# A macaron layer stack on 8 cores: order of the steps beside four MoE rounds, two waits, and a gate's sigmoid

## The chip, the cores and the metric

One Trainium2 chip, 8 cores, every core with the same program on its own 2 of the 16 sequences (256 tokens by 128 channels, float32). The metric is the device time of the slowest core in microseconds, the median over runs of the whole program.

## The reference

```python
x = x + 0.5 * ffn(layernorm(x))            # LoRA-folded linear layer
x = x + mixer(layernorm(x))                # gated recurrence, then attention, 16 heads
x = x + 0.5 * ffn(layernorm(x))
x = x + 0.5 * moe(layernorm(x))            # 8 heads, 8 experts, causal attention
x = x + gla(layernorm(x))                  # recurrence with decay, gated output
x = x + 0.5 * moe(layernorm(x))

# inside gla
gk = log_sigmoid(x @ Wg1 @ Wg2 + bg2) / 16
S = exp(gk_t)[..., None] * S + k_t[..., None] * v_t[..., None, :]
o_t = einsum('bhdv,bhd->bhv', S, q_t) * SCALE
o = o * rsqrt(mean(o * o) + EPS) * g_norm_w
o = (o * (g * sigmoid(g))) @ Wo            # g = x @ Wg
```

## The kernel before

Each core holds its two sequences in SBUF from the first load to the last store. The program has a first part (FFN, both recurrences, the attention of sequence 0) and then four MoE rounds, `r` = 0 to 3: MoE 1 of sequences 0 and 1, MoE 2 of sequences 0 and 1. Beside each round goes a stage of the other sequence, spread over the round by hand: in round 0 the attention of the mixer for sequence 1, its end and its FFN; in rounds 1 and 2 the GLA stage of sequence 0 and of sequence 1; in round 3 nothing. The "following" stage is the next round's front: layer norm, gates, queries and keys.

Every engine runs its own instruction list in program order, and the lists meet at semaphores only. A stage is a generator for each engine; it yields the place at which its next step is due, and `Beside.until(place)` issues all steps due up to there. Nothing moves at run time: a step that waits holds everything behind it on its engine.

The places of a round are: 0 the start; 1 to 8 after expert block 0 to 7 on TensorE, after select 0 to 7 on VectorE, after the exps of MoE head 0 to 7 on ScalarE; 9 to 16 after blocks and selects 8 to 15, and after ScalarE's scaled copy of the transposed probabilities of head 0 to 7; 17 after the weighing (line 1155); 18 to 33 after output groups 0 to 15. In round 0 the lists say 101 for place 1, and so on. The part up to place 17 is called the head of a round below.

On TensorE (`moe_tensor`) the head issues the score rows of two MoE heads (lines 1100, 1102), two expert blocks of three matmuls each (1117 to 1119), and so on four times; then eight times three transposes of a head's probabilities (1143) and one expert block; then the weighing, then 16 groups of expert outputs (1169). Block `j` waits until VectorE's select `j - 2` has emptied its bank (1277). On VectorE (`moe_vector`) the head has the row maxima of two heads (1289), two selects, four times, then eight selects; behind the weighing two multiplies by the coefficients (1314) and the 16 "picks" (1322), two groups ahead of TensorE at most. ScalarE exps each MoE head (1210). The coefficients (1305, 1306) are transposed on TensorE (1134), copied by ScalarE (1226), written to DRAM and loaded again by the SP queue (1257, 1262).

The attention beside round 0 (`attention_tensor`, `attention_scalar`, 16 heads): pair `p` is the scores of heads `2p` and `2p + 1` (793) and the weighing of an earlier group (809); there are two banks for scores, so pair `p` waits for the exps (853) of all heads before `2p` at line 790. ScalarE's exp of head `h` has its own place in the list.

The GLA stage: norm, low-rank gate, queries, keys (1372 to 1374), decay input and values (1377, 427); VectorE splits the values (444); four chunks, each two products (465) and two scans (476); GpSimd multiplies the states by the queries (485), TensorE sums them (495); ScalarE makes the decay (635). Then the output is transposed, its mean square and root are made, and GpSimd multiplies it by the gate. The gate's sigmoid is exp(-g) on ScalarE, plus one on GpSimd (1469), a reciprocal on VectorE (1498).

```python
def until(self, point):
    while self.at is not None and self.at <= point + self.base:
        self.at = next(self.steps, None)
```

## Time and profile before

| | us |
|---|---|
| median of 3 runs (300.15 to 303.11) | 300.76 |
| the profiled execution | 301.71 |
| its span, slowest core (core 1) | 299.9 |
| spans of the eight cores | 295.8 to 299.9 |
| TensorE busy | 262.8 (88%) |
| VectorE busy | 213.0 (71%) |
| ScalarE busy | 124.9 (42%) |
| GpSimd busy | 56.6 (19%) |

The table is from the page of the profiled execution and its times. The span runs from the first to the last instruction of a core; the execution's time has launch and end around it, 1.8 us here. PE is TensorE, PEld its weight load, DVE VectorE, ACT ScalarE, POOL GpSimd. L1117 is line 1117 of the kernel. Round 0 starts near 84 us, rounds 1, 2 and 3 at 143, 200 and 256.6.

### The profile page before, as it was taken

The numbers are of one execution on the slowest core, as the hardware profiler recorded it, in microseconds if no ns is written. First come the engines' busy times: TensorE is split into PE (matmuls) and PEld (weight loads), VectorE is DVE, ScalarE is ACT, GpSimd is POOL, SyncE is SP. The second block draws the span as 40 slices with busy tenths as digits, with TensorE's granted clock in tenths as the row PEclk, the third lists the DMA queues.
The fourth block names the chain that finished last, engine by engine and source line by source line (L and its number), as shares of the span: only waits on it lengthen the run. The fifth ranks groups of instructions, "written<-read, shape, count | busy, mean of one in ns | idle before, by whom it ended". The sixth has DMA issues, their size and how long they took to land.

```text
span 299.9 us, 5130 instructions; the slowest of 8 cores (295.8 to 299.9 us)
## 1 busy us (share of the span) xinstructions
PE 262.8 (88%) x1933; PEld 202.0 (67%) x1933; DVE 213.0 (71%) x532; ACT 124.9 (42%) x356; POOL 56.6 (19%) x57
## 2 busy tenths in 40 slices
PE   8888799997989996979998698799887779998796
PEld 6566685455845565969667377795664669776696
DVE  2649969938576465386869977678798966885673
ACT  2155276821778950013478311316951113575000
POOL 4313016962000000020002521100035220000000
PEclk9899999999999998699999979999999999999799
DMA  7994000000019130000091200006502000094000
GB/s 151 328 323 177 2 0 0 3 2 0 0 46 214 30 71 0 2 0 0 15 248 29 70 0 0 2 0 147 140 5 71 0 0 2 28 238 95 15 2 17
DMA packets 7433, 18.57 MB, mean 62 GB/s; under 512 B 944, under 2 KB 4464, under 8 KB 7152
## 3 DMA queue, kind: packets, MB, share of 16 engines
q1 hardware_dynamic: 7408, 18.24, 23.3%
q8 instruction: 15, 0.25, 0.3%
q14 instruction: 10, 0.08, 0.1%
HBM read 17.81 MB, written 0.43 MB: 61 GB/s over the span
## 4 chain that ended last, share of the span: by engine, by line
PE 55%; DVE 26%; issue 7%; ACT 4%; POOL 4%; DMA 2%; POOLq 0%; SPq 0%; DVEq 0%; ACTq 0%
PE bank L1169 15%; PE bank L191 5%; DVE all_states L476 5%; PE bank L1117 4%; DVE mixer_vaug L1277 4%; PE bank L809 3%; PE bank L1119 3%; PE bank L1118 3%; PE bank L1155 2%; DVE all_turned_place L1322 2%; PE bank L793 2%; DMA moe_coefs<-coefs_out 2%; PE bank L1102 2%; PE bank L1100 2%; PE bank L1143 2%
## 5 line engine op out<-in xcount | busy, mean ns | idle before, releaser
L1277 DVE COPY_PREDICATED mixer_vaug<-moe_onehot,bank 128x512 f32<-128x512 uint32 x64 | 45.3, 729 | 15.4 <-PE bank L1119 15.3
L1169 PE MATMUL bank<-all_pack_moe_o,all_turned_place 128*128 128x128 f32 x352 | 47.9, 288 | 6.6 <-DVE all_turned_place L1322 6.4
L1169 PEld LDWEIGHTS bank<-all_pack_moe_o,all_turned_place 128*128 128x128 f32 x352 | 44.5, 202 | 8.6 <-issue 7.2
L191 PE MATMUL bank<-all_clock_rows 128*128 128x256 bf16 x275 | 39.1, 291 | 1.1 <-POOL all_clock_rows L239 1.1
L1322 DVE TENSOR_TENSOR all_turned_place<-moe_masks,mixer_probs 128x512 f32<-128x512 bf16 x44 | 30.6, 715 | 11.2 <-PE bank L1169 10.9
L1117 PE MATMUL bank<-all_experts_high,moe_n_high 128*128 128x512 f32 x64 | 30.6, 478 | 4.0 <-DVE mixer_vaug L1277 4.0
L191 PEld LDWEIGHTS bank<-all_clock_rows 128*128 128x128 bf16 x275 | 27.1, 104 | 9.7 <-issue 2.9
L1210 ACT ACTIVATE mixer_probs<-mixer_probs,moe_minus_max 128x128 f32<-128x128 f32 x64 | 28.3, 443 | 6.1 <-DVE moe_minus_max L1289 6.0
L1219 ACT ACTIVATE all_turned_place<-bank,moe_top_gate 128x256 f32<-128x256 f32 x64 | 23.4, 418 | 11.6 <-PE bank L1143 11.4
L476 DVE TENSOR_TENSOR_SCAN all_states<-all_decay,all_states 128x256 f32<-128x256 f32 x32 | 27.5, 900 | 0.0
L174 POOL TENSOR_TENSOR all_rstd<-all_var_eps,all_minus_half 128x2 f32<-128x2 f32 x12 | 8.4, 700 | 93.5 <-DVE all_var_eps L169 93.4
L1119 PE MATMUL bank<-all_experts_high,moe_n_low 128*128 128x512 f32 x64 | 25.3, 395 | 0.0
L1118 PE MATMUL bank<-all_low_moe_v,moe_n_high 128*128 128x512 f32 x64 | 25.1, 391 | 0.0
L1169 PE MATMUL bank<-all_pack_moe_o,moe_picked 128*128 128x128 f32 x160 | 23.2, 292 | 1.4 <-DVE moe_picked L1322 1.1
L1169 PEld LDWEIGHTS bank<-all_pack_moe_o,moe_picked 128*128 128x128 f32 x160 | 21.2, 206 | 2.3 <-DVE moe_picked L1322 2.3
L485 POOL TENSOR_TENSOR all_prod<-all_states,all_qT 128x1024 f32<-128x1024 f32 x6 | 14.2, 2373 | 30.3 <-DVE all_states L476 30.3
L1289 DVE CUSTOM_DVE_ANT_0 mixer_probs<-bank,all_pack_moe_masks 128x128 f32<-128x128 f32 x64 | 19.0, 355 | 1.0 <-PE bank L1102 0.6
L1117 PEld LDWEIGHTS bank<-all_experts_high,moe_n_high 128*128 128x128 f32 x64 | 12.0, 188 | 11.4 <-DVE mixer_vaug L1277 8.1
L1143 PE MATMUL bank<-all_pack_ffn,mixer_probs 128*128 128x128 f32 x96 | 16.2, 278 | 1.8 <-ACT mixer_probs L1210 1.8
L1322 DVE TENSOR_TENSOR moe_picked<-moe_masks,mixer_probs 128x512 f32<-128x512 bf16 x20 | 15.0, 750 | 2.2 <-PE bank L1169 1.5
L1143 PEld LDWEIGHTS bank<-all_pack_ffn,mixer_probs 128*128 128x128 f32 x96 | 11.3, 140 | 7.5 <-ACT mixer_probs L1210 2.6
L1155 PE MATMUL bank<-all_turned_place,mixer_vaug 128*64 128x256 f32 (+1 forms) x128 | 13.0, 363 | 2.9 <-DVE mixer_vaug L1277 2.5
(212 smaller groups left out, 440.1 us busy)
## 6 DMA issues: line engine op xcount, KB each, us to landing
moe_masks<-masks_out SPq DMA_DIRECT2D x32, 256.0 KB, 6.6
all_pack_moe_v<-in_moe_v SPq DMA_DIRECT2D x1, 2048.0 KB, 17.1
all_pack_moe_o<-in_moe_o SPq DMA_DIRECT2D x1, 2048.0 KB, 21.8
moe_coefs<-coefs_out SPq DMA_DIRECT2D x8, 256.0 KB, 4.7
all_pack_mix_back<-in_mix_back SPq DMA_DIRECT2D x1, 640.0 KB, 9.0
all_pack_moe_front<-in_moe_front SPq DMA_DIRECT2D x1, 608.0 KB, 11.0
all_pack_mix_front<-in_mix_front SPq DMA_DIRECT2D x1, 581.5 KB, 7.4
all_pack_gla<-in_gla SPq DMA_DIRECT2D x1, 520.5 KB, 22.3
```

The source lines that it names most:

```text
L191: pe.matmul(k.bank[bank][:, T:2 * T], k.clock_rows[:, 0:P], k.clock_rows[:], start=fresh, stop=True, skip_group_check=True)
L476: dve.tensor_tensor_scan(s.M[:, e, :], s.decay[:, n, :], s.kv[:, e, :], 0.0, ALU.mult, ALU.add).then_inc(s.scan_done, 1)
L1117: pe.matmul(out, high, k.experts_high[:, e, :], start=True, stop=False)
L1118: pe.matmul(out, high, k.experts_low[:, e, :], start=False, stop=False)
L1119: pe.matmul(out, low, k.experts_high[:, e, :], start=False, stop=True).then_inc(s.experts_ready, 1)
L1143: ins = pe.transpose(s_banks[h % 2][:, b * P:(b + 1) * P], s.probs[:, h, b * P:(b + 1) * P], w["ident"])
L1169: ins = pe.matmul(acc[:, t * C:(t + 1) * C], s.picked[g % 3][:, j, t * P:(t + 1) * P], w["moe_o"][:, p, e + j, :], start=(g == 0 and j == ...
L1210: ins = act.activation(s.probs[:, h, at], s.probs[:, h, at], ACT.Exp, scale=-1.0, bias=s.minus_max[:, h, t:t + 1], accum_out=s.sums[:, t * ...
L1219: ins = act.activation(s.probsT[:, h, at], s_banks[h % 2][:, at], ACT.Copy, scale=s.top_gate[:, t * EH + h:t * EH + h + 1])
L1277: dve.copy_predicated(s.values[:, t, :, :], s.onehot[:, t, :, e:e + 1].bitcast(U32).broadcast_to([P, EH, EK]), e_banks[j % 2][:, :].rearra ...
L1289: ins = dve.tensor_tensor_reduce(s.probs[:, h, at], s_banks[h % 3][:, at], k.w["mask_rows"][:, at], -1.0, -MASKED, ALU.add, ALU.min, s.min ...
L1322: dve.tensor_tensor(s.picked[g % 3], s.masks[:, p, e:e + 2, :], s.oT[:, p, :].unsqueeze(1).broadcast_to([P, 2, T]), ALU.mult).then_inc(s.p ...
```

## The change

- Every list of places but the first part's changes: GLA steps go forward by half a place to three places (`GLA_AT`; ScalarE's root and last copy by eight and nine; GpSimd's last product goes back by five, with nothing between), attention pairs and exps of round 0 by up to two, its end and FFN by one to three, the next front by one to two (ScalarE's by three). The half places 2.5, 4.5 and 6.5 (and 0.5) are new: between the score rows or maxima of two heads and the first of their blocks or selects.
- The transposes of heads 0 and 1 wait for the maxima of heads 6 and 7, which free their banks, and for the exp of their own head, instead of for the exps of heads 6 and 7. Later transposes wait for the exp of their head too.
- The coefficients are transposed after block 10 instead of 11 (`COEFS_AT`), and made on VectorE after select 9 instead of 8. TensorE's own wait for the last exp goes.
- The sigmoid is exp(-ln(1 + exp(-g))) on ScalarE, four instructions with two waits of the engine on itself; GpSimd's add and VectorE's reciprocal go, and with them a place of VectorE's list.

In `GLA_AT` the entries are, in order, for TensorE: norm transposes; low rank, queries, keys; decay input and values; four value chunks; gate; two state sums; output transposes; gated transposes; projection. ScalarE: norm copy; low-rank copy; decay input and value copy; key and query copies; log; decay; gate; output copy; square; root; last copy.

```diff
 END = 1000
 
 
-GLA_AT = {"tensor": (3, 5, 6, 7, 8, 9, 11, 12, 14, 17, 18, 22, 23), "scalar": (3, 3, 5, 6, 6, 7, 12, 20, 20, 27, 30),
-          "pool": (2, 8, 13, 13, 14, 14, 14), "vector": (0, 1, 6, 8, 10, 12, 13, 16, 20, 22, 24)}
+GLA_AT = {"tensor": (2.5, 4, 5, 6.5, 7, 9, 10, 11, 13, 16, 17, 20, 21), "scalar": (2, 3, 4, 5, 6, 7, 11, 17, 17, 19, 21),
+          "pool": (0, 7, 12, 12, 12, 13, 19), "vector": (0, 0.5, 5, 6.5, 8, 10, 11, 18, 19, 23)}
 
 
 FRONT_STEPS = 15
@@ -72,11 +72,11 @@
 A_END_AT = {"tensor": (36, 37, 38), "scalar": (37,), "vector": (36, 38)}
 A_FFN_AT = {"tensor": (39, 40), "scalar": (39,), "vector": (38, 39, 40)}
 A_FRONT_AT = {"tensor": (41, 42, 43, 44), "scalar": (41, 42, 43, 44), "vector": (40, 41, 44, 44, 44)}
-B_ATTENTION_AT = {"tensor": (44, 44, 101, 101, 103, 103, 105, 105, 107, 107, 109, 109, 110, 110, 111, 111, 112, 112, 113, 113),
-                  "scalar": (44, 44, 101, 102, 103, 104, 105, 106, 107, 108, 109, 109, 110, 110, 111, 111, 113)}
-END_AT = {"tensor": (115, 116, 117), "scalar": (116,), "vector": (115, 117)}
-FFN_AT = {"tensor": (120, 122), "scalar": (120,), "pool": (117, 119), "vector": (117, 119, 122)}
-FRONT_AT = {"tensor": (25, 26, 26, 27), "scalar": (31, 32, 32, 32), "pool": (20, 20), "vector": (25, 25, 30, 32, 33)}
+B_ATTENTION_AT = {"tensor": (44, 44, 101, 101, 103, 103, 104, 104, 105, 105, 107, 107, 108, 108, 109, 109, 110, 110, 112, 112),
+                  "scalar": (44, 44, 101, 102, 103, 104, 105, 106, 107, 107, 108, 108, 109, 109, 110, 110, 112)}
+END_AT = {"tensor": (113, 115, 116), "scalar": (115,), "vector": (114, 116)}
+FFN_AT = {"tensor": (117, 119), "scalar": (118,), "pool": (116, 117), "vector": (116, 117, 121)}
+FRONT_AT = {"tensor": (23, 24, 25, 26), "scalar": (28, 29, 29, 29), "pool": (20, 20), "vector": (23, 24, 28, 30, 31)}
 
 LOG_EXP_SET = "natural_log_exp_and_others"
 
@@ -918,7 +918,7 @@
 Q_BANKS, K_BANKS, LOGIT_BANKS = E_BANKS, ((4, 2), (6, 5)), (1, 7)
 ORDER = [(t, e) for e in range(NE) for t in range(TILES)]
 
-COEFS_AT = 3
+COEFS_AT = 2
 
 
 def moe_stage(nc, k):
@@ -1130,15 +1130,15 @@
     def turn_coefs():
 
         pe.wait_ge(s.coef_ready, r + 1)
-        pe.wait_ge(s.exp_done, of(r, EH, EH))
         pe.transpose(s_banks[2][0:TILES * EH, T:T + P], s.coef[:], w["ident"]).then_inc(s.coefs_turned, 1)
 
     def turn_probs(h):
 
         if h < 2:
-            pe.wait_ge(s.exp_done, of(r, EH - 1 + h, EH))
+            pe.wait_ge(s.max_done, of(r, EH - 1 + h, EH))
         else:
             pe.wait_ge(s.probsT_ready, of(r, h - 1, EH))
+        pe.wait_ge(s.exp_done, of(r, h + 1, EH))
         for b in range(CAUSAL // P):
             ins = pe.transpose(s_banks[h % 2][:, b * P:(b + 1) * P], s.probs[:, h, b * P:(b + 1) * P], w["ident"])
         ins.then_inc(s.probs_turned, 1)
@@ -1177,6 +1177,7 @@
         score_rows(p)
         if p == 0:
             turn_masks()
+        beside.until(AT_HEAD + 2 * p - 0.5)
         for h in (2 * p, 2 * p + 1):
             expert_values(h)
             beside.until(AT_HEAD + h)
@@ -1295,12 +1296,13 @@
     for p in range(PAIRS):
         largest(2 * p)
         largest(2 * p + 1)
+        beside.until(AT_HEAD + 2 * p - 0.5)
         for h in (2 * p, 2 * p + 1):
             select(h)
             beside.until(AT_HEAD + h)
     for h in range(EH):
         select(EH + h)
-        if h == 0:
+        if h == COEFS_AT - 1:
             dve.wait_ge(s.exp_done, of(r, EH, EH))
             chain.link(dve.reciprocal(s.coef[:], s.sums[:]))
             dve.tensor_tensor(s.coef[:], s.coef[:], s.top_gate[:], ALU.mult).then_inc(s.coef_ready, 1)
@@ -1348,10 +1350,10 @@
     s.guess = s.sb("guess", [P, TILES * H])
     s.rs = s.sb("rs", [P, TILES * H])
     s.minus_bg = s.sb("minus_bg", [P, 1])
-    (s.low_psum, s.low_ready, s.gate_psum, s.gate_exp_ready, s.gate_ready, s.one_added, s.sigmoid_ready, s.o_sq_ready,
+    (s.low_psum, s.low_ready, s.gate_psum, s.gate_exp_ready, s.gate_ready, s.sigmoid_ready, s.o_sq_ready,
      s.z_ready, s.guess_ready, s.on_ready, s.gated_ready, s.on_turned, s.onT_ready, s.out_ready, s.x_done, s.oT_ready,
      s.o_rows, s.bg_ready) = s.sems(
-        "low_psum", "low_ready", "gate_psum", "gate_exp_ready", "gate_ready", "one_added", "sigmoid_ready", "o_sq_ready",
+        "low_psum", "low_ready", "gate_psum", "gate_exp_ready", "gate_ready", "sigmoid_ready", "o_sq_ready",
         "z_ready", "guess_ready", "on_ready", "gated_ready", "on_turned", "onT_ready", "out_ready", "x_done", "oT_ready",
         "o_rows", "bg_ready")
     return s
@@ -1440,8 +1442,10 @@
     decay_scalar(act, s, n, -1.0 / GLA_NORM)
     yield at[6]
     act.wait_ge(s.gate_psum, n + 1)
-    act.activation(s.gate[:], x[:, 0:TILES * C], ACT.Copy)
-    act.activation(s.gate_exp[:], x[:, 0:TILES * C], ACT.Exp, scale=-1.0).then_inc(s.gate_exp_ready, 1)
+    chain.link(act.activation(s.gate_exp[:], x[:, 0:TILES * C], ACT.Exp, scale=-1.0))
+    act.activation(s.gate[:], x[:, 0:TILES * C], ACT.Copy).then_inc(s.gate_exp_ready, 1)
+    chain.link(act.activation(s.gate_exp[:], s.gate_exp[:], ACT.Ln, bias=1.0))
+    act.activation(s.gate_exp[:], s.gate_exp[:], ACT.Exp, scale=-1.0).then_inc(s.sigmoid_ready, 1)
     yield at[7]
     act.wait_ge(s.sum_ready, n + 1)
     act.activation(s.oT[:], v[:, 0:T], ACT.Copy, scale=D ** -0.5).then_inc(s.oT_ready, 1)
@@ -1466,8 +1470,6 @@
     query_states(pool, s, n, 1)
     yield at[4]
     pool.wait_ge(s.gate_exp_ready, n + 1)
-    pool.tensor_scalar(s.gate_exp[:], s.gate_exp[:], 1.0, None, ALU.add).then_inc(s.one_added, 1)
-
     pool.tensor_tensor(s.gate[:].rearrange("p (t c) -> p t c", c=C), s.gate[:].rearrange("p (t c) -> p t c", c=C),
                        k.w["gnorm"].unsqueeze(1).broadcast_to([P, TILES, C]), ALU.mult).then_inc(s.gate_ready, 1)
     yield at[5]
@@ -1493,19 +1495,15 @@
         yield at[3 + chunk]
         outer_and_scan(dve, s, k.bank[GLA_V_BANKS[chunk]], None, n, chunk)
     yield at[7]
-
-    dve.wait_ge(s.one_added, n + 1)
-    dve.reciprocal(s.gate_exp[:], s.gate_exp[:]).then_inc(s.sigmoid_ready, 1)
-    yield at[8]
     dve.wait_ge(s.o_sq_ready, n + 1)
     chain.link(dve.tensor_reduce(s.ms[:].rearrange("p (t h) -> p t h", h=H),
                                  s.o_sq[:].rearrange("p (t e h) -> p t h e", e=D, h=H), AX_X, ALU.add))
     dve.tensor_scalar(s.ms[:], s.ms[:], 1.0 / D, RMS_EPS, ALU.mult, ALU.add).then_inc(s.z_ready, 1)
-    yield at[9]
+    yield at[8]
     refine_root(dve, chain, s, s.ms, n)
     dve.tensor_tensor(s.on[:].rearrange("p t (e h) -> p t e h", h=H), u[:, 0:TILES * C].rearrange("p (t e h) -> p t e h", e=D, h=H),
                       s.rs[:].rearrange("p (t h) -> p t h", h=H).unsqueeze(2).broadcast_to([P, TILES, D, H]), ALU.mult).then_inc(s.on_ready, 1)
-    yield at[10]
+    yield at[9]
     dve.wait_ge(s.out_ready, n + 1)
     dve.tensor_tensor(flat(seq(k, n)), flat(seq(k, n)), u[:, 0:TILES * C], ALU.add).then_inc(s.x_done, 1)
 
```

## Rows read from the trace of the kernel before

**Rows 1.** spans and granted clock of the cores, the slowest of them.

```profile
core 1: 299.9 us, clock 0.972
```

**Rows 2.** stretch: us, then PE, PEld, DVE, ACT, POOL busy, PEclk, DMA, GB/s.

```profile
83.00:112.00 29.00, 27.84 (x201) 16.47 (x201) 18.09 (x58) 22.85 (x69) 0.00 (x0) 1.00 0.42 93
...
194.94:251.27 56.33, 48.89 (x349) 38.24 (x349) 45.87 (x116) 22.84 (x74) 11.22 (x10) 1.00 0.20 49
```

**Rows 3.** waits of TensorE, 84 to 112 us: total, times, longest.

```profile
PE bank L1127 <- DVE moe_onehot L1071: 1.3, 1, 1.3
```

**Rows 4.** instructions in order of time, TensorE, round 0: start, us, count.

```profile
88.28 0.50 PE L793 MATMUL bank<-mixer_second_turned 32*128 32x256 f32 x4
...
89.28 0.50 PE L1117 MATMUL bank<-all_experts_high,moe_n_high 128*128 128x512 f32 x1
...
90.17 0.49 PE L1100 MATMUL bank<-moe_kT,moe_qT 64*128 64x128 f32 x4
...
91.02 0.50 PE L1117 MATMUL bank<-all_experts_high,moe_n_high 128*128 128x512 f32 x1
```

**Rows 5.** the same view, ScalarE, round 0.

```profile
89.06 0.67 ACT L853 ACTIVATE all_states<-bank,all_exp_shift 128x512 f32<-128x512 f32 x1
...
89.63 0.39 ACT L1210 ACTIVATE mixer_probs<-mixer_probs,moe_minus_max 128x128 f32<-128x128 f32 x1
...
90.51 0.67 ACT L853 ACTIVATE all_states<-bank,all_exp_shift 128x512 f32<-128x512 f32 x1
...
91.80 0.40 ACT L1210 ACTIVATE mixer_probs<-mixer_probs,moe_minus_max 128x128 f32<-128x128 f32 x1 [0.63 <-DVE moe_minus_max L1289]
...
98.36 0.71 ACT L1219 ACTIVATE all_turned_place<-bank,moe_top_gate 128x256 f32<-128x256 f32 x2
```

**Rows 6.** the same view, TensorE, outputs of round 0; idle before in brackets.

```profile
112.48 2.82 PE L1155 MATMUL bank<-all_turned_place,mixer_vaug 128*64 128x256 f32 x32 [0.47 <-issue]
...
118.88 3.75 PE L1169 MATMUL bank<-all_pack_moe_o,all_turned_place 128*128 128x128 f32 x16 [2.94 <-DVE all_turned_place L1322]
...
128.24 1.16 PE L1169 MATMUL bank<-all_pack_moe_o,moe_picked 128*128 128x128 f32 x8 [1.12 <-DVE moe_picked L1322]
```

**Rows 7.** the same view, VectorE, outputs of round 0.

```profile
115.98 0.42 DVE L910 TENSOR_TENSOR all_x<-all_x,bank 128x256 f32<-128x256 f32 x1 [3.60 <-PE bank L886]
...
117.32 0.69 DVE L1314 TENSOR_TENSOR mixer_probs<-bank,moe_coefs 128x512 f32<-128x512 f32 x1
```

**Rows 8.** the same view, VectorE, round 2.

```profile
215.85 1.26 DVE L476 TENSOR_TENSOR_SCAN all_states<-all_decay,all_states 128x256 f32<-128x256 f32 x2
...
222.33 2.22 DVE L476 TENSOR_TENSOR_SCAN all_states<-all_decay,all_states 128x256 f32<-128x256 f32 x2
...
226.90 1.32 DVE L1277 COPY_PREDICATED mixer_vaug<-moe_onehot,bank 128x512 f32<-128x512 uint32 x2
...
230.35 1.75 DVE L1498 RECIPROCAL mixer_qk<-mixer_qk 128x256 f32<-128x256 f32 x1 [0.97 <-POOL mixer_qk L1469]
```

**Rows 9.** the same view, ScalarE, round 2: the decay.

```profile
215.10 0.42 ACT L635 ACTIVATE all_decay<-all_softplus 128x256 f32<-128x256 f32 x1
```

**Rows 10.** the same view, VectorE, first mixer, beside a GpSimd operation.

```profile
69.72 0.63 DVE L214 SCALAR_TENSOR_TENSOR mixer_rs<-mixer_rs,mixer_guess 128x64 f32<-128x64 f32 x1
...
70.38 0.23 DVE L215 SCALAR_TENSOR_TENSOR mixer_rs<-mixer_rs,mixer_guess 128x64 f32<-128x64 f32 x1
```

**Rows 11.** the same view, TensorE, round 2: the weighing.

```profile
229.44 2.82 PE L1155 MATMUL bank<-all_turned_place,mixer_vaug 128*64 128x256 f32 x32 [0.83 <-DVE mixer_vaug L1277]
```

**Rows 12.** the same view, VectorE and ScalarE, round 3.

```profile
270.01 0.74 DVE L1277 COPY_PREDICATED mixer_vaug<-moe_onehot,bank 128x512 f32<-128x512 uint32 x1 [0.28 <-PE bank L1119]
...
271.13 0.27 ACT L1226 ACTIVATE moe_coefsT<-bank 16x128 f32<-16x128 f32 x1
...
279.45 0.69 DVE L1314 TENSOR_TENSOR mixer_probs<-bank,moe_coefs 128x512 f32<-128x512 f32 x1 [3.52 <-DMA moe_coefs<-coefs_out]
```

**Rows 13.** busy time by stretch, behind the longest wait of round 0's outputs.

```profile
118.90:122.30 3.40, 3.40 (x16) 3.40 (x17) 2.87 (x6) 0.00 (x0) 0.73 (x1) 0.50 0.00 0
```

## The prediction

> **What bounds the kernel now.** I read the spans of the cores first: core 1 is the slowest, so its trace is followed; its span is 299.9 us [rows 1] and the profiled execution took 301.7, against a median of 300.76 us over the runs shown. Then the busy time of the engines by stretch [rows 2]: TensorE is busy 27.8 of 29 us in the head of round 0 and 48.9 of 56.3 in round 2, more than VectorE (18.1 and 45.9). So a round ends when TensorE has done all its work plus what it waited, and an edit is worth what it changes in those waits. Then the waits of TensorE in the head of round 0, 84 to 112 us: a single one of 1.3 us at the start, none after it [rows 3]. That stretch can't be shortened by an order; it can only be lengthened. Last, the instructions in order of time, for the places that the diff moves.
>
> **The head of round 0 (attention of sequence 1 beside expert blocks).** An attention pair takes 1.00 us on TensorE, an expert block 0.89, a pair of MoE score rows 0.85 [rows 4]. On ScalarE an attention exp takes 0.57 us, the exps of one MoE head 0.88 [rows 5]. MoE scores begun at 90.17 [rows 4] reach ScalarE's exp, through VectorE's maximum, at 91.80 [rows 5]: 1.63 us.
> Pair p has two score banks, and so waits for all exps of the pairs before it (line 790, `exp_done`). Before, TensorE's pairs 3, 4, 5, 6, 7 stood at places 5, 7, 9, 10, 11, and the exp that each needs at ScalarE's places 4, 6, 8, 9, 10: one place ahead. After the change the pairs stand at 4, 5, 7, 8, 9, the exps at 4, 6, 7, 8, 9. The same place on ScalarE comes later than on TensorE, since it lies behind the exps of MoE heads. Worked through (times in the frame of before):
> - Pair 3 would start at 90.17, but the exp that it needs runs from 90.51 for 0.57 [rows 5], which with 0.1 to be seen is 91.2. Wait 1.0.
> - Pair 4, after block 4, needs exp 7, which ScalarE runs behind the MoE exps of heads 4 and 5. Scores 4 and 5 start at 92.2, block 4 ends at 93.95; ScalarE gets its maximum 1.63 after the scores, at 93.85, and needs 0.88 + 0.57 + 0.88 + 0.57 = 2.9. Wait 2.9, to 96.85.
> - Pair 5: block 5 and scores 6, 7 and block 6 end at 100.5; ScalarE starts MoE head 6 at 100.4 and needs 0.88 + 2 x 0.57. Wait 2.05.
> - Pair 6: 0.15. Pair 7: it needs two exps that now lie behind the scaled copy of place 9 (0.71 [rows 5]): 1.2. Pair 8 needs the two at place 10 and a copy: 1.6.
> - The transposes of the normalised output (place 15, line 879) now come after block 14; VectorE makes their input behind select 13: 0.7, where the same work ran beside block 15.
> Sum 9.6 us. Nothing hides them: TensorE had no wait there to fill [rows 3]. Bounds: below 7.5, if the copies of places 9 and 10 cost pairs 7 and 8 nothing; above 10.5 with 0.1 more at each of seven handovers.
>
> **The outputs of round 0.** Before, the projection of line 886 stood behind the weighing, and VectorE waited 3.60 us for it [rows 7]; the weighing starts at 112.48 and the first output group at 118.88, 6.4 us later, with 2.94 idle [rows 6]. Now the projection fills the wait for the last select, so after it come the residual add and statistics (1.34, from 115.98 to 117.32 [rows 7]), GpSimd's power 0.8, the norm 0.5, the multiply by the coefficients 0.7 and the first pick 0.6: 4.0 us after the weighing starts. Gain 2.4. The later wait of 1.12 [rows 6] goes, since the FFN norm is early, and so do the FFN's norm transposes between the groups, which at half clock cost about 0.4: gain 1.5. Together -3.9 (-2 to -5.5).
>
> **The GLA rounds 1 and 2**, on round 2. VectorE sets the pace of the head. The value rows are issued one expert block earlier, but the first scan needs the decay, which ScalarE makes at 215.10 behind the exps of head 6 [rows 9]; that chain moves by 0.1. The first scan started at 215.85 [rows 8] and can start at 215.4: 0.45 gained, though it now stands ahead of selects 6 and 7. From there to the end of the last scan both orders have five selects and three chunks. The scan at 222.33 took 2.22 instead of the 1.26 of the one at 215.85 [rows 8], since GpSimd's product was running: that 1.0 goes, because coefficients and a select are now between. But the coefficient multiply (line 1306, two SBUF operands) falls into the same product. Line 214, a like operation, took 0.63 under a GpSimd operation where 0.23 is usual, and ended with it [rows 10]. I take 0.9 here; bounds 0 and 1.4. The last scan so ends 0.5 early, at 226.4. Behind it there were selects 13 to 15; now it is 11 to 15, and there TensorE has to alternate with them, a block with its transposes every 1.02 us (0.74 and 0.28 [rows 12]). The weighing started at 229.44, 2.54 after the last scan's end at 226.90 [rows 8, 11]; now it is 2.54 + 2 x 1.02 = 4.58. Net +1.5 at the start of the weighing.
> In the SBUF rule of the Trainium skill (SBUF — State Buffer, "Who interferes with whom"), a VectorE instruction with two SBUF inputs is fully blocked while a GpSimd instruction that reads SBUF runs. By it the coefficient multiply ends with the product, as line 214 did in this trace; without it the sum would be 0.9 lower in each of the rounds.
> Behind the weighing: the reciprocal ran from 230.35 for 1.75 [rows 8] and held the first coefficient multiply by 1.0 in round 2; it goes. The second state sum (0.57) moves into the wait for select 15. Against that, mean square and root now stand between picks 0 and 2, and each has a round trip to ScalarE in it: picks 1 and 2 come 1.05 and 0.9 late, and GpSimd's gated product meets pick 2. The wait before the next front stays near 1.3. Net -0.5. The narrowed wait of the first transposes removes 0.8 of TensorE idle, but the block behind it waits for select 6, now behind the scan: nothing. ScalarE's Ln and Exp add 0.85 to copies that have over 1 us of room; GpSimd's add, 0.85, goes and stood on no path but the reciprocal's. So +1.0 a round, +2.0 for both; bounds -2.4 and +2.5 a round.
>
> **Round 3.** VectorE waits 3.52 us for the coefficients, 8.3 us after their copy began at 271.13 [rows 12]. That copy moves one block up (1.02) and the transposes start 0.3 earlier through the narrowed wait; but the coefficients come one select later, so the copy begins at 270.0: -1.1 on this core. On cores where the load landed sooner the weighing is next in line after a few tenths; I take -0.9 (-0.3 to -1.3).
>
> **Sum:** 9.6 - 3.9 + 2.0 - 0.9 = +6.8, span 306.7, profiled execution 308.5, median 307.6 us.
>
> **The rivals.**
> - *The clock falls in the new waits.* The half clock stood in 118.9 to 122.3 (granted 0.50, the lower level of 1.2 GHz [rows 13]), behind the 2.94 us idle; what ran there would have taken half as long at the full clock. The new head of round 0 has a wait of 2.9 and one of 2.05, the GLA heads one near 3. Two such stretches more: +3.2, 310.8 us. For it: idle of that size came ahead of this one; against it: in round 2 idle of the same kind left the clock up. The Trainium skill (TensorE: Matmul & The Clock Gate, "HAM oscillation") says that waits between bursts drop the engine to half clock; by that rule it is this case.
> - *The GLA rounds gain what the moves aim at.* VectorE's idle ahead of its value rows is filled, the coefficient multiply isn't blocked, the reciprocal's 1.0, the sum's 0.57 and the 0.8 before the transposes all count: -2.4 a round, as the lower bound above. 9.6 - 3.9 - 4.8 - 0.9 = 0: 300.8 us. Against it stands the decay at 215.10.
> - *Faster: the pairs of round 0 don't wait.* If ScalarE, which is idle 6 us of that head [rows 2], had the exps ready, the head would cost 0 to 2: with the GLA rounds as forecast 298 to 300, with their gain 291 to 293. It decides from a head under 6.5 us longer together with the GLA gain, or under 0 alone. Against it: the exps are behind the MoE exps in program order, and ScalarE's idle lies where it waits for maxima of scores that TensorE issues only after the pair.
> - *The narrowed waits do nothing.* True for rounds 1 and 2, 0.3 in round 3: in the sum already.
>
> **How the numbers follow.** Forecast 0.56, clock 0.16, GLA gain 0.15, faster 0.13. A difference of 1% is about what a measurement of this kernel can tell. The forecast's bounds, combined without taking all at one end, are 303.5 to 312; clock adds up to 313. The range 300.5 to 313 leaves out the faster case and a part of the ends. Slower by over 1% (above 303.8): the first two and a part of the third above its middle, 0.73. Within 1%: most of the third and the near edge of the faster case, 0.15. Faster: the rest of it, 0.12.
>
> **What would show it.** Right: TensorE waits for ScalarE's line 853 in round 0, longest near 3 us, together 8 to 10; the weighing of round 0 starts near 121.9 instead of 112.5; the first output group 4 us after it; in round 2 no reciprocal, the line 1306 stretched, the weighing some 4.5 us after the last scan. Wrong: a head of round 0 without those waits, or GLA rounds below 54 us.

## The result, and the profile after

The changed kernel took 311.92 us (median of 4 runs, 311.33 to 312.95) against 300.98 us before, measured beside it: 1.036 times the time, 95% interval 1.0296 to 1.0417. The forecast was 307.6 us in a range of 300.5 to 313.0. So the sign and the range held, and the size was missed by 4.3 us. Where a ratio below differs a little from that of the medians beside it, a few slow executions, several of them with one half of the cores at a lower clock, are left out of the ratio.

Every core is slower than the slowest of before [rows 1], and the slowest is another one. Spans and granted clock of the cores, kernel after:

```profile
core 0: 306.5 us, clock 0.972
core 1: 305.7 us, clock 0.972
...
core 3: 310.2 us, clock 0.950
core 4: 308.9 us, clock 0.950
```

Core 1 can be compared with core 1 of before stretch by stretch. A stretch runs from the transposes of the masks (the first TensorE work of a round that waits for VectorE) to the weighing, line 1155, and from there to the next masks:

| core 1, us | before | after | change | forecast |
|---|---|---|---|---|
| round 0, head | 28.32 | 42.09 | +13.8 | +9.6 |
| round 0, weighing to next masks | 31.81 | 24.80 | -7.0 | -3.9 |
| round 1 | 56.80 | 57.65 | +0.9 | +1.0 |
| round 2 | 56.33 | 57.72 | +1.4 | +1.0 |
| round 3 to the end | 42.5 | 39.4 | -3.1 | -0.9 |
| span | 299.9 | 305.7 | +5.8 | +6.8 |

On this core errors of both signs cancel: the head of round 0 lost 4.2 us more than forecast, and everything behind it together came out 5.2 us better than forecast. Core 1 was granted 0.972 on average in both kernels. Core 3, now the slowest, was granted 0.950; its head of round 0 took 44.01 us.

Waits of TensorE on core 1, 84 to 126 us, kernel after (us in total, times, longest; before there was only the third row, [rows 3]):

```profile
PE bank L793 <- ACT all_states L853: 6.5, 4, 2.9
PE bank L809 <- ACT mixer_oT L843: 1.6, 1, 1.6
PE bank L1127 <- DVE moe_onehot L1071: 1.3, 1, 1.3
PE bank L879 <- DVE mixer_on L904: 0.6, 1, 0.6
```

The same waits one by one, TensorE in order of time on core 1 (idle before the instruction in brackets):

```profile
91.13 0.50 PE L793 MATMUL bank<-mixer_second_turned 32*128 32x256 f32 x4 [0.97 <-ACT all_states L853]
...
96.82 0.50 PE L793 MATMUL bank<-mixer_second_turned 32*128 32x256 f32 x4 [2.88 <-ACT all_states L853]
...
104.07 0.66 PE L793 MATMUL bank<-mixer_second_turned 32*128 32x256 f32 x4 [2.00 <-ACT all_states L853]
...
111.87 0.50 PE L793 MATMUL bank<-mixer_second_turned 32*128 32x256 f32 x4 [0.70 <-ACT all_states L853]
...
115.67 0.64 PE L809 MATMUL bank<-all_states,mixer_second_vaug 128*32 128x256 f32 x8 [1.56 <-ACT mixer_oT L843]
...
123.84 0.44 PE L879 MATMUL bank<-all_pack_ffn,mixer_on 128*128 128x128 f32 x2 [0.58 <-DVE mixer_on L904]
```

The six are 0.97 + 2.88 + 2.00 + 0.70 + 1.56 + 0.58 = 8.69 us. The first two are the forecast's 1.0 and 2.9 for pairs 3 and 4, the third its 2.05 for pair 5. They explain 8.7 of the 13.8 us. In the rest TensorE is busy. The head of round 0 as a whole, busy time by stretch (PE, PEld, DVE, ACT, POOL, then granted clock, DMA share, GB/s): core 1 of before, core 1 after, and core 1 of experiment 2 below, which has the same work in its head as after:

```profile
84.16:112.48 28.32, 27.85 (x202) 16.50 (x202) 17.44 (x54) 23.19 (x69) 0.00 (x0) 1.00 0.43 95
...
84.07:126.16 42.09, 32.99 (x206) 19.16 (x206) 17.25 (x55) 23.39 (x69) 0.00 (x0) 0.88 0.28 64
...
85.54:115.41 29.87, 28.37 (x205) 17.04 (x206) 17.29 (x55) 23.25 (x69) 0.00 (x0) 1.00 0.36 91
```

TensorE is busy 5.1 us longer. At the full clock the same work takes 0.5 more than before (28.37 against 27.85): these are the four matmuls of the projection, line 886, which stood behind the weighing. The other 4.6 us are the clock: 8.7 + 0.5 + 4.6 = 13.8. Where it fell, in the same columns, core 1 after:

```profile
92.00:98.00 6.00, 3.12 (x27) 1.47 (x23) 1.84 (x9) 3.27 (x11) 0.00 (x0) 0.95 0.91 221
98.00:100.00 2.00, 2.00 (x9) 1.11 (x7) 0.17 (x1) 0.00 (x0) 0.00 (x0) 0.50 0.14 41
100.00:104.00 4.00, 2.07 (x11) 1.14 (x11) 2.40 (x10) 2.11 (x7) 0.00 (x0) 0.89 0.00 0
104.00:111.00 7.00, 6.93 (x33) 3.47 (x33) 0.73 (x1) 3.39 (x11) 0.00 (x0) 0.52 0.00 0
```

Behind the wait of 2.88 and again behind the one of 2.00 the grant falls to 0.50, the lower level of 1.2 GHz. The four grants together make some 10 us at that level, and TensorE is busy in most of them, so close to half of that is lost. On core 3 two such stretches make the head's mean grant 0.81 where core 1 has 0.88, and its TensorE is busy 35.3 us for the same work.

Round 2 on core 1, VectorE in order of time, kernel after, to be read against [rows 8, 9, 10]:

```profile
219.76 0.74 DVE L1278 COPY_PREDICATED mixer_vaug<-moe_onehot,bank 128x512 f32<-128x512 uint32 x1
...
223.32 1.28 DVE L476 TENSOR_TENSOR_SCAN all_states<-all_decay,all_states 128x256 f32<-128x256 f32 x2 [1.07 <-ACT all_decay L635]
...
229.05 1.12 DVE L1308 TENSOR_TENSOR moe_coef<-moe_coef,moe_top_gate 128x16 f32<-128x16 f32 x1
...
233.19 1.26 DVE L476 TENSOR_TENSOR_SCAN all_states<-all_decay,all_states 128x256 f32<-128x256 f32 x2
```

TensorE and GpSimd in the same stretch:

```profile
225.26 0.50 PE L1117 MATMUL bank<-all_experts_high,moe_n_high 128*128 128x512 f32 x1 [2.94 <-DVE mixer_vaug L1278]
...
230.23 0.28 PE L1133 MATMUL bank<-all_pack_ffn,moe_coef 128*16 128x128 f32 x1 [0.95 <-DVE moe_coef L1308]
...
238.96 2.82 PE L1155 MATMUL bank<-all_turned_place,mixer_vaug 128*64 128x256 f32 x32 [0.26 <-DVE mixer_vaug L1278]
```

```profile
227.78 2.36 POOL L485 TENSOR_TENSOR all_prod<-all_states,all_qT 128x1024 f32<-128x1024 f32 x1 [4.94 <-DVE all_states L476]
```

The first scan starts 223.32 - 208.61 = 14.71 us after the masks; before it was 215.85 - 201.09 = 14.76. It now stands ahead of selects 6 and 7 and waits 1.07 for the decay, and TensorE waits 2.94 for the select behind it. The last scan ends at 234.45 (233.19 + 1.26), 25.84 us after the masks, where it was 25.89 before, and the weighing starts 4.51 us later instead of 2.46. So nearly all of the 2.0 us that this head grew by stands behind the last scan. The multiply by the gates, line 1308, takes 1.12 us and ends at 230.17, as GpSimd's product does (230.14).

Behind the weighing of round 0 on core 1, TensorE, kernel after, against [rows 6]:

```profile
126.16 2.82 PE L1155 MATMUL bank<-all_turned_place,mixer_vaug 128*64 128x256 f32 x32 [0.42 <-issue]
...
130.27 2.02 PE L1169 MATMUL bank<-all_pack_moe_o,all_turned_place 128*128 128x128 f32 x16 [0.92 <-DVE all_turned_place L1324]
```

4.11 us instead of 6.40, and the output groups at full clock: 16 matmuls in 2.02 us, where they took 3.75.

### The profile page after: what moved, and what is told of

It reads as the page before. It is cut to its first block, busy times and chain, and to the rows that moved or that the text cites. A ratio compares the mean times of both kernels' runs of the same rounds, so it can differ in the third digit from the quotient of the medians.

```text
span 310.2 us, 5158 instructions; the slowest of 8 cores (305.7 to 310.2 us)
## 1 busy us (share of the span) xinstructions
PE 267.2 (86%) x1933; PEld 204.2 (66%) x1933; DVE 208.1 (67%) x530; ACT 126.9 (41%) x360; POOL 54.2 (17%) x55
## 4 chain that ended last, share of the span: by engine, by line
PE 56%; DVE 24%; ACT 10%; issue 5%; POOL 2%; DMA 2%; SPq 0%; DVEq 0%; ACTq 0%; POOLq 0%
PE bank L1169 16%; PE bank L1117 4%; PE bank L191 4%; DVE all_states L476 4%; PE bank L1119 3%; PE bank L1118 3%; PE bank L809 3%; DVE mixer_vaug L1278 3%; ACT mixer_probs L1211 3%; PE bank L793 3%; DVE all_norm L183 2%; PE bank L1143 2%; POOL all_rstd L174 2%; ACT all_states L853 2%; PE bank L1155 2%
## 5 line engine op out<-in xcount | busy, mean ns | idle before, releaser
L1169 PE MATMUL bank<-all_pack_moe_o,all_turned_place 128*128 128x128 f32 x352 | 45.4, 278 | 3.0 <-DVE all_turned_place L1324 2.9
L1169 PEld LDWEIGHTS bank<-all_pack_moe_o,all_turned_place 128*128 128x128 f32 x352 | 42.3, 194 | 4.2 <-issue 2.3
L1117 PE MATMUL bank<-all_experts_high,moe_n_high 128*128 128x512 f32 x64 | 32.7, 512 | 7.0 <-DVE mixer_vaug L1278 6.7
L1119 PE MATMUL bank<-all_experts_high,moe_n_low 128*128 128x512 f32 x64 | 27.6, 431 | 0.0
L476 DVE TENSOR_TENSOR_SCAN all_states<-all_decay,all_states 128x256 f32<-128x256 f32 x32 | 26.0, 851 | 2.2 <-ACT all_decay L635 2.2
L1118 PE MATMUL bank<-all_low_moe_v,moe_n_high 128*128 128x512 f32 x64 | 27.3, 426 | 0.0
L1143 PE MATMUL bank<-all_pack_ffn,mixer_probs 128*128 128x128 f32 x96 | 17.5, 294 | 0.0
L1324 DVE TENSOR_TENSOR moe_picked<-moe_masks,mixer_probs 128x512 f32<-128x512 bf16 x20 | 13.8, 692 | 3.5 <-PE bank L1169 3.3
L1143 PEld LDWEIGHTS bank<-all_pack_ffn,mixer_probs 128*128 128x128 f32 x96 | 12.5, 150 | 5.2 <-issue 1.6
L1119 PEld LDWEIGHTS bank<-all_experts_high,moe_n_low 128*128 128x128 f32 x64 | 13.3, 208 | 3.2
```

What stands on the lines that cost most here:

```text
L476: dve.tensor_tensor_scan(s.M[:, e, :], s.decay[:, n, :], s.kv[:, e, :], 0.0, ALU.mult, ALU.add).then_inc(s.scan_done, 1)
L1117: pe.matmul(out, high, k.experts_high[:, e, :], start=True, stop=False)
L1118: pe.matmul(out, high, k.experts_low[:, e, :], start=False, stop=False)
L1119: pe.matmul(out, low, k.experts_high[:, e, :], start=False, stop=True).then_inc(s.experts_ready, 1)
L1143: ins = pe.transpose(s_banks[h % 2][:, b * P:(b + 1) * P], s.probs[:, h, b * P:(b + 1) * P], w["ident"])
L1169: ins = pe.matmul(acc[:, t * C:(t + 1) * C], s.picked[g % 3][:, j, t * P:(t + 1) * P], w["moe_o"][:, p, e + j, :], start=(g == 0 and j == ...
```

## The experiments

**1. The attention list alone**

```diff
 # kernel before
+B_ATTENTION_AT = {...103, 103, 104, 104, 105, 105, 107, 107, ...}   # the changed list; all else as before
```

> The kernel before with only the changed places of the attention steps in round 0. My theory (each pair of scores now stands at the place of the exp that it needs, and TensorE waits there): waits of TensorE for line 853 and line 843 of 8 to 9 us in the head of round 0, and the half clock that comes with them, the masks-to-weighing stretch of round 0 at 41 to 45 us instead of 28.3, the outputs of round 0 and the later rounds as before: 314 us (311 to 318). Rival (the longer head came from the other moves beside it, the attention places being neutral): 301 us, as before.

Measured: 314.07 us (312.83 to 315.69), 1.0386 of before, interval 1.0336 to 1.0436. The heads of round 0 took 38.9 us on core 1, 40.8 on cores 0 and 6 and up to 45.0 on core 4, with 6.7 us of waits for line 853 on core 0; the 38.9 is below the 41 to 45 of the theory. This one list costs as much as the whole change.

**2. The change without the attention list**

```diff
 # kernel after
-B_ATTENTION_AT = {...}   # changed
+B_ATTENTION_AT = {...}   # that of before
```

> The changed kernel with the attention places of before. My theory: all of the loss was there, so the head of round 0 returns to some 29 us and the gain of the outputs of round 0 (first group 4 us after the weighing, not 6.4) stays; with the GLA rounds 1 to 2 us longer each this gives 298 us (295 to 301), faster than before. Rival (the GLA rounds carry a good part of the loss): 303 us or more.

Measured: 301.25 us against 302.01, 0.9948, interval 0.9914 to 0.9981. So the rest of the change gains about half a per cent, and experiments 1 and 2 together give back the result (1.0386 x 0.9948 = 1.033, measured 1.036). The time is 3 us above my 298 and just outside its range: the head of round 0 took 29.88 us on six cores, 1.6 above before, and 32.8 on two. The steps of the round's end, moved ahead, cost the 1.6: experiment 3 shows it too.

**3. Only the round's end and the feed-forward front**

```diff
 # kernel before, with the two lists of after
-END_AT = {"tensor": (115, 116, 117), "scalar": (116,), "vector": (115, 117)}
+END_AT = {"tensor": (113, 115, 116), "scalar": (115,), "vector": (114, 116)}
 # and FFN_AT
```

> The kernel before with only the changed places of the mixer's end and the FFN in round 0. My theory: the weighing of round 0 starts 0.5 to 1 us later (wait before line 879), the first output group comes 4.1 us after it instead of 6.4, and the half-clock stretch behind the long wait goes or shrinks: 298 us (296 to 300). Rival (TensorE has other waits that take the place of the one removed): 300 to 301.5.

Measured: 299.26 us, 0.990, interval 0.9859 to 0.9941. Head of round 0: 29.9 (four cores), 31.4 (two), 32.85 (two); weighing to first output group 4.11 instead of 6.40; from there to the next masks 20.8 instead of 24.2 to 25.4. So a loss of 1.6 or more ahead of the weighing, and a gain of 2.3 + 3.4 to 4.6 behind it.

**4. The waits of round 0 filled**

```diff
 # kernel after; matmuls without use in TensorE's waits of the head of round 0
+def fill(j):
+    if r == 0 and j in FILL:             # FILL = {3: 12, 4: 42, 6: 28, 8: 12, 9: 20}
+        pe.wait_ge(s.selected, of(r, j, SEL))
+        for _ in range(FILL[j]):
+            pe.matmul(e_banks[(j + 1) % 2][:, 0:P], k.clock_rows[:, 0:P], k.clock_rows[:, 0:P], ...)
```

> The changed kernel with small bfloat16 matmuls on zeros put ahead of attention pairs 3, 4, 5, 7 and 8 in round 0 (12, 42, 28, 12, 20 of 128 columns), into the expert bank that is free next; they change no result. My theory: the waits for the exps stay (TensorE is then busy in place of idle) but the granted clock stays at 2.4 GHz through the head, which takes 37 to 38 us instead of 42 to 44: 307 us (305 to 309). Rival (the head is long because of the waits alone, the half clock lying under them): 311 to 312, as the changed kernel.

Measured: 309.0 us (307.88 to 310.5), 1.0218, interval 1.0171 to 1.0265. On core 2 the grant never fell in the head. That stretch, busy time and clock as above:

```profile
84.10:122.40 38.30, 34.99 (x319) 23.43 (x319) 17.25 (x55) 23.39 (x69) 0.00 (x0) 1.00 0.30 71
```

Its length at the full clock is 38.3 us, 10.0 above before; the forecast had 9.6. That is a bound from above, since the added matmuls, and their own wait for a select, need not have fitted the waits; TensorE still waited 1.8 us for the exps there. From below, the waits and the projection on core 1 give 8.7 + 0.5 = 9.2. So of the 13.8 us on core 1 the clock has 3.8 to 4.6, and on core 3 at least 5.7. The two ways of counting need not agree: slow stretches also shorten the waits behind them, as the third wait shows, 1.31 us on core 3 where core 1 has 2.00.

The other seven cores took 39.8 to 41.1. They lost the clock at the start of the head, before the first added matmul (91.8 us on core 1); from 92.2 us on all eight were granted 1.00. Core 3, same columns:

```profile
84.00:92.20 8.20, 7.53 (x30) 4.34 (x31) 4.93 (x21) 4.37 (x15) 0.00 (x0) 0.58 0.49 92
92.20:126.00 33.80, 30.68 (x297) 20.96 (x297) 13.28 (x38) 19.28 (x54) 0.00 (x0) 1.00 0.24 58
```

The 309.0 is at the edge of the 305 to 309 of the theory; the clock was held wherever a wait had been filled.

**5. The last scan one step later**

```diff
 # kernel of experiment 2
-"vector": (0, 0.5, 5, 6.5, 8, 10, 11, 18, 19, 23)
+"vector": (0, 0.5, 5, 6.5, 8, 10, 13, 18, 19, 23)
```

> The changed kernel with the attention's old places, as in the run without the new ones, and one more edit: the place of the last GLA chunk on the vector engine goes from 11 back to 13, as it was before. Theory (the last scan is simply one step too early; the steps of VectorE between it and the weighing are what lengthened the stretch before the weighing): the last scan ends about 2.5 us before the weighing instead of 4.6, and the stretch from the masks' transposes to the weighing in rounds 1 and 2 falls from 30.3 to 28.2-29.0 us; the kernel is about 3 us faster than the run it is made from, 297 to 299. Rival (the weighing is set by the number of GLA steps ahead of it on all engines, wherever the last one stands, since what is moved forward displaces a selection on VectorE anyhow): the distance falls to about 2.5, the stretch stays at 30.0 or more, and the time stays at 301.

Measured: 301.97 us, 1.001 of before, interval 0.9983 to 1.0037. My theory fell. The head of round 2 went from 30.35 to 30.8 us on core 1. The last scan ended 3.14 us before the weighing instead of 4.51, but 27.6 us after the masks instead of 25.8: the time only changed its place. The waits of TensorE in that head, core 1, show what had stayed (masks to weighing, round 2):

```profile
PE bank L1117 <- DVE mixer_vaug L1278: 3.8, 4, 3.0
PE bank L1133 <- DVE moe_coef L1308: 1.0, 1, 1.0
PE bank L495 <- POOL all_prod L485: 0.9, 1, 0.9
```

**6. All four chunks at their old places on VectorE**

```diff
 # kernel of experiment 2
-"vector": (0, 0.5, 5, 6.5, 8, 10, 11, 18, 19, 23)
+"vector": (0, 0.5, 5, 8, 10, 12, 13, 18, 19, 23)
```

> The changed kernel with the attention's old places and all four GLA chunks on the vector engine at their places of before (8, 10, 12, 13 in place of 6.5, 8, 10, 11). Theory (the first chunk is asked for before ScalarE has its decay, VectorE stands 1.1 us in that wait with selections behind it, and TensorE pays with the one 2.9 us wait for a selection): that wait falls to about 1.1, and the stretch from the masks to the weighing in rounds 1 and 2 falls from 30.3 to 28.0-29.0 us; about 298 us. Rival (the earlier steps of the other three engines lengthen the stretch, not the scans): it stays at 30.0 to 31.0, 301 to 302 us.

Measured: 299.07 us, 0.9912, interval 0.9882 to 0.9942; heads of 28.6 and 28.7 us in rounds 1 and 2 on nearly all cores. The theory held. What is left above before, 0.6 and 0.4 us, was not taken apart. The same view, round 2, core 1:

```profile
PE bank L495 <- POOL all_prod L485: 2.0, 2, 1.0
PE bank L1117 <- DVE mixer_vaug L1278: 0.9, 1, 0.9
PE bank L1394 <- DVE all_states L465: 0.4, 1, 0.4
```

and VectorE there:

```profile
212.76 1.25 DVE L476 TENSOR_TENSOR_SCAN all_states<-all_decay,all_states 128x256 f32<-128x256 f32 x2
...
215.41 0.17 DVE L1308 TENSOR_TENSOR moe_coef<-moe_coef,moe_top_gate 128x16 f32<-128x16 f32 x1
```

The first scan starts 14.80 us after the masks (197.96), as in both other kernels, and without a wait: the two selects that had stood behind it are now done ahead of it. The multiply takes 0.17 us; no product runs there. The edit moves four chunks at once. Experiment 5 shows that the last of them alone gives nothing; which of the other three gives how much was not run.

**7. The waits and COEFS_AT alone**

```diff
 # kernel before
-COEFS_AT = 3
+COEFS_AT = 2
 # turn_coefs, turn_probs and the place of the coefficients on VectorE as in the change
```

> The kernel before with nothing but the narrowed waits: turn_probs waits for its own exponential, turn_coefs no longer for the last one, COEFS_AT = 2, and the reciprocal and multiply of the coefficients behind selection 9 in place of 8. Theory: rounds 0 to 2 are unchanged within 0.3 us each because the weighing waits there for work of other engines; round 3, which has no GLA beside it, loses 0.8 to 1.3 us between the masks and its outputs; 299.5 to 300.5 against 301. Rival (the waits never bound anything): 300.7 to 301.3, round 3 the same within 0.3. Second rival (selection 9 ahead of the reciprocal delays the coefficients by 0.9 us in every round): 302 to 305.

Measured: 300.84 us against 301.44, 0.9974, interval 0.9949 to 0.9998. Rounds 0 to 2 did not gain. In round 3 the head is 0.27 us longer (18.84) and the first output group comes 3.20 us after the weighing on six cores and 3.7 to 3.8 on two, where it was 3.4 to 5.0. So the edit helps the cores on which the load of the coefficients had been late, and nearly nothing elsewhere. The theory's 299.5 to 300.5 was missed: 300.84 lies where the rival had it.

**8. The sigmoid alone**

```diff
 # kernel before, places as they were
-    pool.tensor_scalar(s.gate_exp[:], s.gate_exp[:], 1.0, None, ALU.add).then_inc(s.one_added, 1)
-    dve.reciprocal(s.gate_exp[:], s.gate_exp[:]).then_inc(s.sigmoid_ready, 1)
+    chain.link(act.activation(s.gate_exp[:], s.gate_exp[:], ACT.Ln, bias=1.0))
+    act.activation(s.gate_exp[:], s.gate_exp[:], ACT.Exp, scale=-1.0).then_inc(s.sigmoid_ready, 1)
```

> The kernel before with nothing but the gate's sigmoid made on ScalarE (Exp, Copy, Ln, Exp; GpSimd's addition and VectorE's reciprocal gone), all places as before. Theory: ScalarE has the idle time for the two added functions, and the 0.4 us of reciprocal that stood in the middle of VectorE's outputs is gone; rounds 1 and 2 are each 0 to 1 us shorter behind the weighing, 299 to 301. Rival (ScalarE is the engine that PE waits for at the end of a GLA round, and 1.3 us more of it stands ahead of what it waits for): rounds 1 and 2 are each about 1 us longer, 302.5 to 303.5.

Measured: 302.09 us against 301.44, 1.0007, interval 0.9985 to 1.0028: no difference. On core 5, which kept its clock, weighing to first group took 3.32 us in both rounds, where before it was 5.0 and 4.17. On five others it took 5.5 to 5.6 in round 2, with stretches at half clock. So my 299 to 301 was missed. On cores that keep the clock the edit does its work, on the others the clock takes it back; that the edit itself makes the clock fall is not shown.

**9. The parts that pay, together**

```diff
 # kernel before + END_AT, FFN_AT of after + experiment 7 + experiment 8
```

> The kernel before with the parts of the change that the runs so far speak for: new places of the round's end and of the feed-forward front, narrowed waits with COEFS_AT = 2, the sigmoid on ScalarE; attention, GLA and the attention front stand at their places of before. Theory (the parts add up): round 0 gives what the run with the two lists alone gave (299.3), round 3 some 1 us more, GLA rounds keep their 28.3 us before the weighing: 296.5 to 298.5, faster than both kernels. Rival (the gains of round 3 and of the sigmoid are only slack taken elsewhere): 299 to 300, the same as with the two lists alone.

Measured: 300.17 us, 0.9956, interval 0.991 to 1.0001: above the 296.5 to 298.5 of the theory. But the cores tell more than the sum (spans and clock):

```profile
core 2: 290.0 us, clock 0.988
...
core 5: 290.3 us, clock 0.988
...
core 7: 298.5 us, clock 0.966
```

Five cores ended at 290.0 to 291.8 us. Core 7 has the same instructions and lists of waits; its clock fell behind waits of 1.3 us and less. Busy time and clock by stretch, core 7:

```profile
84.00:92.00 8.00, 7.29 (x27) 4.23 (x27) 4.75 (x22) 4.37 (x15) 0.00 (x0) 0.58 0.44 102
168.00:175.00 7.00, 5.52 (x39) 3.63 (x43) 3.61 (x6) 0.28 (x2) 3.69 (x3) 0.76 0.00 0
186.00:192.00 6.00, 5.09 (x29) 4.89 (x30) 3.10 (x6) 1.57 (x5) 1.08 (x2) 0.72 0.00 0
228.00:232.00 4.00, 3.54 (x22) 2.45 (x24) 1.09 (x2) 0.00 (x0) 1.80 (x3) 0.57 0.00 0
245.00:249.00 4.00, 3.90 (x20) 3.66 (x19) 2.18 (x4) 0.94 (x3) 1.06 (x1) 0.58 0.02 4
```

**10. The same with TensorE kept at work in its short waits**

```diff
 # kernel of experiment 9; keep_clock issues bf16 matmuls of 256 columns whose result nobody reads
         pe.wait_ge(s.oT_ready, of(r - 1, 2, 2))
+        keep_clock(pe, k, Q_BANKS[0], 10, fresh=True)     # ahead of the wait for the next norm
 ...
+        keep_clock(pe, k, S_BANKS[2], 10, fresh=True)     # ahead of the wait for the one-hot masks
         pe.wait_ge(s.onehot_ready, r + 1)
 ...
+        if r in (1, 2) and h >= EH - 2:                   # ahead of blocks 14 and 15
+            keep_clock(pe, k, S_BANKS[2], (4, 8)[h - EH + 2], fresh=True)
 ...
+    if r in (1, 2):                                       # ahead of the weighing
+        keep_clock(pe, k, S_BANKS[2], 6, fresh=True)
```

> The kernel before with the parts that pay (new places of the round's end and the feed-forward front, narrowed waits, sigmoid on ScalarE) and with matmuls without use in TensorE's short waits: 10 ahead of the wait for the next round's norm, 10 ahead of the wait for the one-hot masks, 4, 8 and 6 ahead of the last two blocks and of the weighing in the two GLA rounds. Nothing of the computation changes. Theory (cores differ only by where the granted clock falls to half behind these waits; the six cores without much of it ended at 290 to 292): the stretches at half clock in rounds 1 to 3 go on most cores, the slowest core ends at 292 to 296 and the time is 294 to 298, 2 to 6 us under the run without the added matmuls. Rival (the clock falls elsewhere as often, and the added matmuls cost what they take where the wait was shorter): 300 to 303.

Measured: 294.89 us (294.68 to 295.53) against 301.78, 0.9783, interval 0.9758 to 0.9808. The eight spans are 291.3 to 293.0. The clock, not the lists, had made the slowest core of experiment 9.

**11. The same matmuls in the kernel before**

```diff
 # kernel before + the added lines of experiment 10
```

> The kernel before with the same added matmuls and nothing else. Theory of the clock: 296 to 299 against 301, since before has half-clock stretches behind the same waits in rounds 1 and 2 (0.83 of full in one slice of each). Rival (they only cost their own time, about 1 us a round): 301 to 304.

Measured: 302.24 us, 1.0003, interval 0.9975 to 1.0032: no gain, so the rival held. The heads and outputs of rounds 1 and 2 were the same on all cores to 0.1 us (24.91 from the first group to the masks), so the clock was held there, and weighing to first group fell from 5.0 to 4.1 in round 1; but the stretch behind it cost 1.1 us more than the 23.8 of before, and round 0, where before lost its clock behind the idle 2.94 us [rows 6, 13], still took 24.3 to 26.6 us there. What the filling gave it took back; the long wait of round 0 it did not touch. The trimmed filling of experiment 12 was not tried on the kernel before.

**12. Fewer of them**

```diff
 # kernel of experiment 10
-        keep_clock(pe, k, S_BANKS[2], 10, fresh=True)
+        if r == 0:
+            keep_clock(pe, k, S_BANKS[2], 10, fresh=True)
```

The ten ahead of the one-hot masks ran 1.27 us in round 1, where nothing had been waited for:

```profile
140.44 1.27 PE L191 MATMUL bank<-all_clock_rows 128*128 128x256 bf16 x10
```

> The version with the parts that pay and the added matmuls, but the 10 ahead of the one-hot masks stand in round 0 alone. In the later rounds TensorE did not wait there (no idle ahead of line 1127 in round 1), and the stretch from the first output group to the next masks grew by 1.1 us a round with them (23.82 to 24.92 us). Theory (they fill no wait there and only cost their time): 1.1 us less in each of rounds 1, 2 and 3, so 3.3 us less than the 294.9 measured with all of them: 291.3 to 292.0, all eight cores within 2 us. Rival (they are what keeps the clock up through the start of the head): the stretches at half clock come back on some cores, and the slowest core ends as before, 294 to 298.

Measured: 292.05 us (291.84 to 293.42) against 301.55, 0.9702, interval 0.9664 to 0.974: 3% faster than the kernel before, 6% faster than the change, and at the edge of the theory's 291.3 to 292.0. The cores:

```profile
core 0: 290.4 us, clock 1.000
...
core 3: 289.3 us, clock 0.994
...
core 7: 289.8 us, clock 0.993
```

Core 7's stretch from 84 to 92 us, 0.58 in experiment 9, in this kernel:

```profile
84.00:92.00 8.00, 7.91 (x53) 4.47 (x51) 6.17 (x25) 6.30 (x21) 0.00 (x0) 1.00 0.34 85
```

## Why the prediction came out as it did

- **Head of round 0.** The mechanism and the engine were right, and the waits nearly so: forecast 1.0, 2.9, 2.05, 0.15, 1.2, 1.6 and 0.7, seen 0.97, 2.88, 2.00, none for pair 6, 0.70, 1.56, 0.58 on core 1. The forecast let the projection fill the wait for the last select, at no cost; it cost its 0.5 us, and that wait stayed (0.47 before, 0.42 after). At the full clock the head is 9.2 to 10.0 us longer, against 9.6. The term failed in leaving out the clock: 3.8 to 4.6 us on core 1, at least 5.7 on core 3. I had this as a rival at 0.16, worked out at 310.8, which is nearer to the 311.92 than the forecast. The forecast's own wait of 2.9 was of the size of the 2.94 in [rows 6, 13], so the clock belonged in the sum. The Trainium skill (TensorE: Matmul & The Clock Gate, "HAM oscillation") describes a kernel whose matmul bursts start at half clock behind DMA waits of some 3 to 5 us. The waits here were shorter, 2.88 and 2.00 us, and the clock fell behind them too, with 0.50 granted in 98 to 100 us; the measurement decides.
- **Outputs of round 0.** The weighing to the first group: 4.11 us against the forecast's 4.0. Behind that -4.7 on core 1 where the forecast took -1.5. The step that failed is that the half clock of before [rows 13] was counted with 0.4 only. Cores of experiment 1 that kept the full clock there (0 and 6) took 23.2 us with the old order, where core 1 of before took 25.4 and core 1 after takes 20.7. So the order is worth 2.5 and the clock 2.2.
- **Rounds 1 and 2.** +0.9 and +1.4 against +1.0 each. The head grew by 2.3 and 2.0, not 1.5: the first scan did not come 0.45 earlier but 0.05, since the decay's chain did not move, and so the last scan was not 0.5 earlier either. The 4.58 us behind it held (measured 4.51). The multiply was blocked on core 1 as forecast (1.12 less the usual 0.2). The SBUF rule of the Trainium skill (SBUF — State Buffer, "Who interferes with whom") agrees with this row: the two-input multiply ended when GpSimd's product did. But the 0.9 is not the price of that blocking. In experiment 2, core 1, round 2, the multiply ran free and VectorE waited for a block instead:

```profile
219.99 0.74 DVE L1278 COPY_PREDICATED mixer_vaug<-moe_onehot,bank 128x512 f32<-128x512 uint32 x1 [0.83 <-PE bank L1119]
...
220.90 0.20 DVE L1308 TENSOR_TENSOR moe_coef<-moe_coef,moe_top_gate 128x16 f32<-128x16 f32 x1
```

That head is 30.35 us long, as is the one with the blocked multiply. On core 3 of after the multiply took 0.18 behind a wait of 1.05, in a head of 30.56. So "without it the sum would be 0.9 lower" is refuted. Behind the weighings the gain was 0.6 in round 2 against 0.5, and 1.5 in round 1, where core 1 of before had lost its clock (5.00 us to the first group; 4.11 on core 3 of before, which kept it).
- **Why the GLA rounds lose.** I had put it on the number of selects behind the last scan. Experiment 5 shows that this is where the time is seen, not what causes it. Experiment 6 shows that the places of the chunks on VectorE cause 1.7 us a round of it. That it is the first chunk, placed ahead of two selects whose operand is there while its own is not, is the likeliest reading and not shown alone: the first scan starts 14.7 to 14.8 us after the masks in every version, behind a wait of 1.07 for the decay after the change, and without a wait where the two selects stand ahead of it.
- **Round 3.** -3.1 against -0.9 on core 1: half of it up to the first group and half behind it. The second half is there because that core had lost its clock there before (0.91 granted from 281 us to the end, 1.00 after). Experiment 7 shows the edit itself at a few tenths of a per cent.
- **The sum.** 5.8 on core 1 against 6.8 forecast is near by errors of opposite sign, which is luck: +4.2 in the head of round 0, -5.2 in the rest. The metric goes by the slowest core, and core 3 had one of the two lowest mean grants: +10.3 in span against the slowest of before. I forecast one core's path; the time is that of the worst of eight, which differ in their clock.
- **The rivals.** That the pairs would not wait (0.13) is refuted by the four waits for line 853. That the GLA rounds would gain 2.4 each is refuted by the table. That the narrowed waits do nothing holds for rounds 0 to 2.

## What to carry to other kernels

A step moved ahead on one in-order engine is worth what its operand allows: look first for when the operand is ready, and put the step there, since an earlier place can turn the work behind it into waiting. Where TensorE is the bound, price each new wait twice, once for its length and once for the clock behind it, and do it for the slowest core and not for the one whose trace is open. When cores of one program end 8 us apart, look at the granted clock by stretch before changing any order: with the order of experiment 9, matmuls without use in the short waits were worth some 8 us, more than the order itself. On the kernel before they gave nothing: its long wait of round 0 stayed unfilled, and where there was no wait ten of them cost their own 1.1 us.

## What the runs showed of the hardware

- Eight cores with the same program got different clocks: in experiment 9 from 0.965 to 0.994, with spans from 290.0 to 298.5 us. The grant fell on core 7 behind waits of about 1.2 us (line 198) and of 1.1 and 0.8 us close together (lines 1117 and 1155), and on core 2, with the same waits to 0.1 us, it did not at most of the same places.
- With the waits filled, all cores were granted 0.993 or more and ended within 1.1 us of each other (experiment 12).
- In experiment 4 no core's grant fell behind a filled wait (1.00 from 92.2 to 126 us on all eight).
- A multiply of 128 x 16 elements took 1.12 us beside GpSimd's product and 0.17 us without it.
- What stays open: why cores differ in where the grant falls. No run here varied that alone.
